# Attention products with each head in its own half of TensorE's rows

## Chip, cores and metric

One Trainium2 chip, all 8 cores. Every core runs the same program on its own two of the sixteen sequences and none talks to another. The metric is the device time in microseconds of the slowest core.

## What is computed

Two transformer layers on x of shape 16 x 256 x 128, fp32. The change touches the first attention only (16 heads of size 8):

```python
def _L0_attn_ref(x, Wq, bq, Wk, bk, Wv, bv, Wp, bp):      # x is layer-normed
    q, k, v = heads(Wq, bq), heads(Wk, bk), heads(Wv, bv)   # (N, 16, S, 8)
    att = jax.nn.softmax(jnp.einsum('nhsd,nhtd->nhst', q, k) * SCALE, axis=-1)
    y = jnp.einsum('nhst,nhtd->nhsd', att, v)
    return jnp.einsum('nsd,ed->nse', merge(y), Wp) + bp
x = x + _L0_attn_ref(_layernorm(x), ...)
x = x + _L0_ffn_ref(_layernorm(x), ...)
x = x + _L1_attn_ref(_layernorm(x), ...)                    # linear attention
x = x + _L1_ffn_ref(_layernorm(x), ...)                     # ternary weights, relu squared
```

## The kernel before

A core holds two sequences (n = 0, 1) of 256 tokens. q and k are kept in fp32 accuracy by splitting each into three bf16 parts (high, middle, low). The parts are written to DRAM (`qk_parts`, L348) and read back as *stacks* (`stack`, L367 to L376), so that 6 groups of 8 rows, 48 rows, hold the part products that a head needs. Heads go in pairs: head 2j has its rows at partitions 0 to 47 (`half` 0), head 2j+1 at 64 to 111 (`half` 1). `q_stack[n]` holds both halves of a pair in the same columns. `k_stack[n]` has a copy for each half in which the other head's rows are zero; memsets on POOL and VectorE (`set_q`, `set_k`) zero them. So a product contracts over all 128 rows and the zeros take the other head out.

For each head m a product of maxima (L903, `max_matmul`, two of 128 x 256 outputs) gives logits with queries on partitions. VectorE reduces them to negated row maxima (L682). For heads 0 to 9 of sequence 0 this product runs in fp32 from `q_direct` and `k_masked` instead (`DIRECT = 10`, L902), while the stacks travel. After every four heads (a group g) the maxima are split into two bf16 parts (L691, L696), transposed by TensorE (L941), copied by ScalarE to `neg_maxT` (four rows: two parts for each half) and sent by a DMA to rows 48 to 51 of `q_stack` (`send_max`, L382). The matching rows of `k_stack` are ones for the own half and zeros for the other (`face_max`, sent by `ones_for_max`, L365), so that the score product (L917, `score_matmul`, keys on partitions) comes out with the maximum subtracted. ScalarE takes its exponential (L565) and the product P·V (L956, eight fp32 products a head group and token tile pair, in column quarters) sums it up.

The order on all engines comes from one written plan (`plan`). In step s TensorE does, for t = 0, 1 in turn, the product of maxima of head s and the score product of head s - 13 (`LAG = 13`). Stages hang behind steps: rounding of the maxima 1 and 2 steps after a group's last head, `send_max` 4 after, P·V 2 and 4 steps after a score group. Steps 0 to 12 have maxima only, 13 to 31 both, 32 to 44 scores only, with the first sequence's tail (TAIL, L981 to L1071) in between. The second sequence's tail follows.

Both banks of a kind are rings of three (`RING = 3`): L903 of head m waits for the reduction of head m - 3, L917 of head e for the exponential of head e - 3. TensorE waits for `stack_in[n]` at head 10 and at head 16, and for `max_rows_in[g]` at the first score of each group.

SP's queue issues in this order: eight loads, the ones for sequence 0, twelve writes of parts, the ones for sequence 1, the four reads of stack 0, then copies of maxima and the four reads of stack 1 as the plan has them.

Of the kernel before, what the change touches and what calls it, by code (L numbers as in the profile page):

```python
# [25 lines left out]
F32 = mybir.dt.float32  # L26
BF16 = mybir.dt.bfloat16
# [5 lines left out]
P = 128  # L33
BANK = 512
D = 128
S = 256
# [3 lines left out]
PAIRS = H // 2  # L40
HID = 512
HC = HID // P
RK = 16
# [7 lines left out]
K_SLOTS = [slice(3, 6), slice(1, 3), slice(0, 1)]  # L51
GROUPS = 6
ROWS = GROUPS * DK
MAX_ROWS = slice(ROWS, ROWS + 4)
HALF = 64

GROUP = 4
# [17 lines left out]
W4_COLS = 657  # L75
# [4 lines left out]
RING = 3  # L80
# [50 lines left out]
def two_layer_kernel(nc, x, xT, w1, w2, w3, w4, ident_in, face_max, out):  # L131
    ctx = ExitStack()
    with ctx:
        def sb(name, shape, dt=F32):
            return ctx.enter_context(nc.sbuf_tensor(name, shape, dt))
# [4 lines left out]
        def sem(name):  # L140
            return ctx.enter_context(nc.semaphore(name))

        per_seq = range(N)
# [39 lines left out]
        parts = [sb(f"parts{n}", [P, 2, 3, S], BF16) for n in per_seq]  # L183
        rest = [sb(f"rest{n}", [P, 2, S]) for n in per_seq]
        q_stack = [sb(f"q_stack{n}", [P, PAIRS, S], BF16) for n in per_seq]
        k_stack = [sb(f"k_stack{n}", [P, 2, PAIRS, S], BF16) for n in per_seq]

        q_direct = sb("q_direct", [P, S])
        k_masked = sb("k_masked", [P, MASKED_RING, S])
# [7 lines left out]
        neg_maxT = sb("neg_maxT", [4, n_groups, GROUP // 2 * S], BF16)  # L197
# [31 lines left out]
        score_bank = [psum(f"score_bank{i}") for i in range(RING)]  # L229
# [17 lines left out]
        ident_in_sem, xT_in = sem("ident_in"), sem("xT_in")  # L247
        consts_made, blank_made = sem("consts_made"), sem("blank_made")
        ident_bf_made = sem("ident_bf_made")
        set_by_pool = [sem(f"set_by_pool{n}") for n in per_seq]  # L250
        set_by_dve = sem("set_by_dve")
        max_rows_in = [sem(f"max_rows_in{g}") for g in range(n_groups)]
        v_pads = sem("v_pads")
        ln_stats = {t: sem(f"ln_stats_{t}") for t in norms}
# [32 lines left out]

        PLAN = plan()
        PART_WRITES = 2 * 3
        STACK_READS = 5  # L290

        def w1c(name, width=P):
            return w1_sb[:, W1[name]:W1[name] + width]
# [7 lines left out]
        def tile_of(t, width=P):  # L301
            return slice(t * width, (t + 1) * width)
# [14 lines left out]
                        stages[name](n)  # L317


        def set_q(engine, n):  # L320
            return engine.memset(q_stack[n][:, :, :].bitcast(F32), 0.0)

        def set_k(engine, n, half):
            return engine.memset(k_stack[n][:, half].bitcast(F32), 0.0)

        POOL_SETS = [2, 3]
        DVE_SETS = 1

        block = ctx.enter_context(nc.Block())

        @block.sync
        def _(sp):
            sp.dma_start(x_sb[0][:, :, :], x[0]).then_inc(x_in[0], 16)
            sp.dma_start(w1_sb[:, :], w1).then_inc(w1_in, 16)
            sp.dma_start(ident[:, :], ident_in).then_inc(ident_in_sem, 16)
            sp.dma_start(x_sb[1][:, :, :], x[1]).then_inc(x_in[1], 16)
            sp.dma_start(w3_sb[:, :], w3).then_inc(w3_in, 16)
            sp.dma_start(w4_sb[:, :], w4).then_inc(w4_in, 16)
            sp.dma_start(w2_sb[:, :], w2).then_inc(w2_in, 16)
            sp.dma_start(xT_sb[:, :, :], xT).then_inc(xT_in, 16)  # L340

            def write_parts(n, part):

                for a, slots in enumerate((Q_SLOTS, K_SLOTS)):
                    sp.wait_ge((part_hi, part_mid, part_lo)[part], 2 * n + a + 1)
                    dst = parts_dram[n, slots[part], :, a, :].rearrange("g p s -> p g s")
                    src = parts[n][:, a, part:part + 1, :].broadcast_to(dst.shape)
                    sp.dma_start(dst, src).then_inc(parts_out[n], 16)  # L348

            def split(n):  # L350
                if n == 0:
                    ones_for_max(0)
                    for part in range(3):
                        write_parts(0, part)
                    write_parts(1, 0)
                else:
                    for part in range(1, 3):
                        write_parts(1, part)

            def ones_for_max(n):  # L360

                sp.wait_ge(set_by_pool[n], POOL_SETS[n])
                if n == 0:
                    sp.wait_ge(set_by_dve, DVE_SETS)
                sp.dma_start(k_stack[n][MAX_ROWS], face_max).then_inc(stack_in[n], 16)  # L365

            def stack(n):  # L367
                if n == 0:
                    ones_for_max(1)

                sp.wait_ge(parts_out[n], 16 * PART_WRITES)
                src = parts_dram[n].rearrange("g (d j h) a s -> a h (g d) j s", j=PAIRS, h=2)
                for half in range(2):
                    rows = slice(half * HALF, half * HALF + ROWS)
                    sp.dma_start(k_stack[n][rows, half], src[1, half]).then_inc(stack_in[n], 16)  # L375
                    sp.dma_start(q_stack[n][rows], src[0, half]).then_inc(stack_in[n], 16)  # L376

            def send_max(g):

                n, first = g // GROUPS_PER_SEQ, g % GROUPS_PER_SEQ * GROUP // 2  # L380
                sp.wait_ge(maxT_done, g + 1)
                sp.dma_start(q_stack[n][MAX_ROWS, first:first + GROUP // 2, :], neg_maxT[:, g, :]).then_inc(max_rows_in[g], 16)  # L382

            def store(n):
                sp.wait_ge(x4_done, TT * (n + 1))
                sp.dma_start(out[n], x4[n][:, :, :]).then_inc(out_done, 16)

            run_plan(stages={"split": split, "stack": stack, "send_max": send_max, "out": store})
            sp.wait_ge(out_done, 16 * N)

        @block.gpsimd
        def _(pool):
# [1 line left out]
            pool.memset(half_pow[:, :], -0.5).then_inc(consts_made, 1)  # L394
            pool.memset(minus_one[:, :], -1.0).then_inc(consts_made, 1)
            pool.wait_ge(consts_made, 2)

            def set_stacks(n, halves):
                set_q(pool, n).then_inc(set_by_pool[n], 1)
                for half in halves:  # L400
                    set_k(pool, n, half).then_inc(set_by_pool[n], 1)

            set_stacks(0, [0])

            def ones_beside_v(_):
                pool.wait_ge(v_pads, N)
# [57 lines left out]
            def apply(n):  # L464
                if n == 1:
                    pool.wait_ge(w1_in, 16)
                    pool.tensor_tensor(bk_masked[:, :], w1c("head_mask", H), w1c("bk", 1).broadcast_to([P, H]), ALU.mult).then_inc(bk_masked_done, 1)
                    for s in per_seq:
                        pool.memset(v_hat[s][:, :, :, :, :], 0.0).then_inc(v_pads, 1)
                    ones_beside_v(n)  # L470
                    set_stacks(1, [0, 1])

            def low_part(n):

# [127 lines left out]
        def _(dve):  # L602

            nc.vector.memset(blank[:, :].bitcast(F32), 0.0).then_inc(blank_made, 1)  # L604
            set_k(nc.vector, 0, 1).then_inc(set_by_dve, 1)

            def norm_stats(t, n, src, src_done):
                for i in range(TT):
# [211 lines left out]
        def _(pe):  # L820
# [68 lines left out]
            def max_matmul(m, t):  # L889
                n, j, half = head(m)  # L890
                if t == 0:
                    if m == 0:
                        pe.wait_ge(q_direct_done, 1)
                    if m < DIRECT:
                        pe.wait_ge(k_masked_done, m + 1)
                    if m in (DIRECT, H):
                        pe.wait_ge(stack_in[n], 16 * STACK_READS)
                    if m >= RING:
                        pe.wait_ge(max_done, m - RING + 1)
                out_cols = max_bank[m % RING][:, tile_of(t, S)]  # L900
                if m < DIRECT:
                    return nc.tensor.matmul(out_cols, q_direct[:, tile_of(t)], k_masked[:, m % MASKED_RING, :], start=True, stop=True)  # L902
                return nc.tensor.matmul(out_cols, q_stack[n][:, j, tile_of(t)], k_stack[n][:, half, j, :], start=True, stop=True)  # L903

            def score_matmul(e, t):
                n, j, half = head(e)
                if t == 0:
                    if e == 0:
                        pe.wait_ge(part_rest, 2 * N)
                        pe.wait_ge(centred_done, 2)  # L910
                        pe.wait_ge(fbv_done, 1)
                        pe.wait_ge(stack_in[0], 16 * STACK_READS)
                    if e % GROUP == 0:
                        pe.wait_ge(max_rows_in[e // GROUP], 16)
                    if e >= RING:
                        pe.wait_ge(exp_done, e - RING + 1)
                return nc.tensor.matmul(score_bank[e % RING][:, tile_of(t, S)], k_stack[n][:, half, j, tile_of(t)], q_stack[n][:, j, :],  # L917
                                        start=True, stop=True)

            def core(m, e):  # L920
# [153 lines left out]
def build_program():  # L1074
    nc = bass.Bass("TRN2", target_bir_lowering=False)
    shapes = {"x": (N, P, TT, D), "xT": (P, N, S), "w1": (P, W1_COLS), "w2": (P, W2_COLS), "w3": (P, W3_COLS),
              "w4": (RK, W4_COLS), "identity": (P, P), "face_max": (4, 2, PAIRS, S)}
# [49 lines left out]
```

## Time and profile before

| | us |
|---|---|
| median of 3 runs (lowest, highest) | 93.26 (92.47, 93.32) |
| profiled execution, span of the slowest core (core 1) | 91.3 |
| spans of the 8 cores in it | 88.6 to 91.3 |
| busy on that core: TensorE / VectorE / ScalarE / GpSimd | 74.8 / 58.4 / 41.9 / 31.1 |
| weight loads (beside the products) | 48.8 |

The span runs from the first to the last instruction of a core; the device time lies some 2 us above it. A product's duration in the trace is its latency with a modelled end, so the rate of products is read from their starts. PEld is the load of weights, which runs beside the products. PEclk is the granted clock of TensorE, 1.00 for 2.4 GHz and 0.50 for 1.2 GHz.

### The profile page before, as it was taken

Reading aid. Unit: us, or ns where it says so; the run is one execution under the profiler, and the core shown is the slowest. Engines: PE = TensorE matmul, PEld = TensorE weight load, DVE = VectorE, ACT = ScalarE, POOL = GpSimd, SP = SyncE. Lnnn points to the kernel's source line nnn. Section 1 sums busy time; section 2 is a strip of 40 time slices with the busy share of each in tenths; the row PEclk is TensorE's granted clock in tenths of the full one; section 3 lists DMA queues with packets and bytes.
Section 4 is the critical chain, followed back from the end, with each engine's and each line's share of the span. In section 5 each row is a group of like instructions: output and inputs, shape, how many; then the busy total and the mean of one; then the engine's idle time right before and its main releaser. Section 6 shows DMA issues by size and latency. Waiting matters only on the chain.

```text
span 91.3 us, 1947 instructions; the slowest of 8 cores (88.6 to 91.3 us)
## 1 busy us (share of the span) xinstructions
PE 74.8 (82%) x500; PEld 48.8 (53%) x500; DVE 58.4 (64%) x181; ACT 41.9 (46%) x95; POOL 31.1 (34%) x54
## 2 busy tenths in 40 slices
PE   2990099999990299999999979999999889697970
PEld 1320088868670157654455335744479577495860
DVE  4524826797662068799977770742971998985770
ACT  0007015878321032878768749586434363611510
POOL 5422993049400000005999995036000215000000
PEclk9999755799999755799999999999999999999999
DMA  0959922688399994000000000000000000001001
GB/s 15 205 148 293 289 97 86 202 216 158 100 129 170 151 148 48 4 2 2 11 2 1 0 2 0 9 4 0 0 0 7 0 0 0 0 7 57 0 0 57
DMA packets 7882, 5.98 MB, mean 65 GB/s; under 512 B 520, under 2 KB 7336, under 8 KB 7864
## 3 DMA queue, kind: packets, MB, share of 16 engines
q1 hardware_dynamic: 7872, 5.86, 30.3%
q8 instruction: 4, 0.07, 0.3%
q14 instruction: 6, 0.05, 0.2%
HBM read 3.99 MB, written 1.84 MB: 64 GB/s over the span
## 4 chain that ended last, share of the span: by engine, by line
PE 56%; DMA 12%; DVE 11%; SPq 7%; issue 6%; ACT 3%; POOL 1%; DVEq 1%; ACTq 0%; POOLq 0%
PE pv_bank L956 10%; PE score_bank L917 9%; PE max_bank L903 8%; DMA q_stack<-qk_parts 7%; DMA x_sb<-x 5%; SPq L348 3%; PE turn_max_bank L941 3%; PE max_bank L822 2%; DVE xn L636 2%; PE score_bank L832 2%; PE max_bank L1061 2%; PE max_bank L1006 2%; SPq L375 1%; PE pv_bank L822 1%; ACT parts L514 1%
## 5 line engine op out<-in xcount | busy, mean ns | idle before, releaser
L682 DVE TENSOR_REDUCE neg_max<-max_bank 128x2 f32<-128x512 f32 x32 | 21.7, 689 | 9.3 <-PE max_bank L903 6.8
L565 ACT ACTIVATE probs<-score_bank 128x512 f32<-128x512 f32 x32 | 18.2, 593 | 8.4 <-PE score_bank L917 8.3
L903 PE MATMUL max_bank<-k_stack,q_stack 128*128 128x256 bf16 x44 | 11.9, 313 | 3.9 <-DMA q_stack<-qk_parts 3.9
L917 PE MATMUL score_bank<-q_stack,k_stack 128*128 128x256 bf16 x64 | 14.7, 287 | 0.0
L956 PE MATMUL pv_bank<-probs,v_hat 128*32 128x256 f32 x128 | 10.0, 390 | 0.1
L902 PE MATMUL max_bank<-k_masked,q_direct 128*128 128x256 f32 x40 | 9.9, 394 | 0.2 <-ACT k_masked L525 0.2
L903 PEld LDWEIGHTS max_bank<-k_stack,q_stack 128*128 128x128 bf16 x44 | 4.5, 106 | 8.9 <-issue 7.7
L902 PEld LDWEIGHTS max_bank<-k_masked,q_direct 128*128 128x128 f32 x40 | 7.7, 201 | 1.7 <-issue 0.6
L917 PEld LDWEIGHTS score_bank<-q_stack,k_stack 128*128 128x128 bf16 x64 | 6.1, 102 | 2.3 <-issue 1.2
L500 ACT ACTIVATE neg_maxT<-turn_max_bank 4x512 bf16<-4x512 bf16 x8 | 4.6, 575 | 5.9 <-PE turn_max_bank L941 5.9
L429 POOL TENSOR_SCALAR row_scale<-abs_sum 128x4 f32<-128x4 f32 x1 | 0.3, 257 | 18.0 <-DVE abs_sum L675 18.0
L416 POOL TENSOR_TENSOR rstd_a<-var_eps_a,half_pow 128x2 f32<-128x2 f32 x4 | 2.8, 692 | 8.9 <-DVE var_eps_a L622 8.9
L964 PE MATMUL max_bank<-blank 128*128 128x512 bf16 x10 | 4.4, 626 | 1.6 <-DVE blank L604 1.6
L416 POOL TENSOR_TENSOR rstd_f<-var_eps_f,half_pow 128x2 f32<-128x2 f32 x2 | 1.4, 709 | 12.0 <-DVE var_eps_f L622 12.0
L441 POOL TENSOR_SCALAR tern_pos<-w_sb,half_scale,row_scale 128x128 f32<-128x128 f32 (+1 forms) x5 | 5.3, 1052 | 0.2 <-POOL neg_half L433 0.2
L442 POOL TENSOR_SCALAR tern_neg<-w_sb,neg_half,row_scale 128x128 f32<-128x128 f32 (+1 forms) x5 | 5.3, 1056 | 0.0
L956 PEld LDWEIGHTS pv_bank<-probs,v_hat 128*32 128x32 f32 x128 | 2.6, 108 | 3.8 <-issue 3.6
L822 PE MATMUL pv_bank<-ident,xn 128*128 128x128 f32 x2 | 0.7, 434 | 4.7 <-DVE xn L636 4.7
L500 ACT ACT_TABLE_LOAD x1 | 1.3, 1283 | 6.9 <-PE turn_max_bank L822 6.9
L525 ACT ACTIVATE k_masked<-score_bank,bk_masked,w_sb 128x256 f32<-128x256 f32 x8 | 4.0, 560 | 0.3 <-PE max_bank L902 0.3
L636 DVE TENSOR_SCALAR xn<-x_sb,mv_a,rstd_a 128x128 f32<-128x128 f32 x4 | 2.6, 1085 | 1.9 <-POOL rstd_a L416 1.9
L794 DVE TENSOR_TENSOR hid<-hid 128x256 f32<-128x256 f32 x8 | 3.2, 414 | 0.9 <-ACT hid L593 0.9
(219 smaller groups left out, 148.4 us busy)
## 6 DMA issues: line engine op xcount, KB each, us to landing
w_sb<-w SPq DMA_DIRECT2D x1, 904.0 KB, 8.6
qk_parts<-parts SPq DMA_DIRECT2D x4, 192.0 KB, 3.1
k_stack<-qk_parts SPq DMA_DIRECT2D x4, 192.0 KB
q_stack<-qk_parts SPq DMA_DIRECT2D x4, 192.0 KB
w_sb<-w SPq DMA_DIRECT2D x1, 512.0 KB, 6.5
qk_parts<-parts SPq DMA_DIRECT2D x4, 128.0 KB, 3.1
w_sb<-w SPq DMA_DIRECT2D x1, 266.0 KB, 3.0
x_sb<-x SPq DMA_DIRECT2D x2, 128.0 KB, 3.6
```

Of the source, the lines that this page charges most:

```text
L416: pool.tensor_tensor(rstd[t][n][:, :], var_eps[t][n][:, :], half_pow[:, :], ALU.pow).then_inc(ln_rstd[t], 1)
L441: pool.tensor_scalar(tern_pos[:, m, cols], src, half_scale[:, c:c + 1], row_scale[:, c:c + 1], ALU.is_gt, ALU.mult).then_inc(tern_signs, 1)
L442: pool.tensor_scalar(tern_neg[:, m, cols], src, neg_half[:, c:c + 1], row_scale[:, c:c + 1], ALU.is_lt, ALU.mult).then_inc(tern_signs, 1)
L500: nc.scalar.activation(dst, src, ACT.Copy).then_inc(signal, 1)
L565: nc.scalar.activation(probs[:, e % PROBS_RING, :], score_bank[e % RING][:, :], ACT.Exp, scale=SCALE).then_inc(exp_done, 1)
L636: nc.vector.tensor_scalar(xn[n][:, t, :], x_sb[n][:, t, :], mv["a0"][n][:, t, 0:1], rstd["a0"][n][:, t:t + 1], ALU.subtract, ALU.mult).the ...
L682: nc.vector.tensor_reduce(neg_max[:, m // GROUP, :, m % GROUP], max_bank[m % RING][:, :].rearrange("p (t s) -> p t s", t=TT), AX.X, ALU.ma ...
L902: return nc.tensor.matmul(out_cols, q_direct[:, tile_of(t)], k_masked[:, m % MASKED_RING, :], start=True, stop=True)
L903: return nc.tensor.matmul(out_cols, q_stack[n][:, j, tile_of(t)], k_stack[n][:, half, j, :], start=True, stop=True)
L917: return nc.tensor.matmul(score_bank[e % RING][:, tile_of(t, S)], k_stack[n][:, half, j, tile_of(t)], q_stack[n][:, j, :], start=True, sto ...
L956: ins = nc.tensor.matmul(pv_bank[32 * c:32 * c + 32, b * S:(b + 1) * S], v_hat[n][:, t, a, 4 * b + c, :], probs[:, (g * GROUP + c) % PROBS ...
L964: nc.tensor.matmul(prep_bank[0][:, :], blank[:, 0:P], blank[:, :], start=True, stop=True)
```

## The change

`k_stack` loses its axis for the half: each head's rows are at their own partitions only. Products take the partitions of one half: 48 rows for maxima (`product_rows`), 50 for scores (`all_rows`: 48 and 2 rows of maxima). All memsets of the stacks go, with their semaphores. The ones become `(2, PAIRS, S)` and are sent twice for each sequence, right behind the loads. A group's maxima go in two DMAs, two rows to each half, so TensorE waits for 32 instead of 16 on `max_rows_in`.

```diff
-MAX_ROWS = slice(ROWS, ROWS + 4)
+MAX_ROWS = 2
-        k_stack = [sb(f"k_stack{n}", [P, 2, PAIRS, S], BF16) for n in per_seq]
+        k_stack = [sb(f"k_stack{n}", [P, PAIRS, S], BF16) for n in per_seq]
-        STACK_READS = 5
+        STACK_READS = 6
+        def product_rows(half):
+            return slice(half * HALF, half * HALF + ROWS)
+        def max_rows(half):
+            return slice(half * HALF + ROWS, half * HALF + ROWS + MAX_ROWS)
+        def all_rows(half):
+            return slice(half * HALF, half * HALF + ROWS + MAX_ROWS)
@@ sync
+            def ones_for_max(n):
+                for half in range(2):
+                    sp.dma_start(k_stack[n][max_rows(half)], face_max).then_inc(stack_in[n], 16)
             sp.dma_start(xT_sb[:, :, :], xT).then_inc(xT_in, 16)
+            for n in per_seq:
+                ones_for_max(n)
@@ split
-                    ones_for_max(0)
@@ stack
-                if n == 0:
-                    ones_for_max(1)
-                    sp.dma_start(k_stack[n][rows, half], src[1, half]).then_inc(stack_in[n], 16)
+                    sp.dma_start(k_stack[n][rows], src[1, half]).then_inc(stack_in[n], 16)
@@ send_max
-                sp.dma_start(q_stack[n][MAX_ROWS, first:first + GROUP // 2, :], neg_maxT[:, g, :]).then_inc(max_rows_in[g], 16)
+                for half in range(2):
+                    sp.dma_start(q_stack[n][max_rows(half), first:first + GROUP // 2, :],
+                                 neg_maxT[MAX_ROWS * half:MAX_ROWS * (half + 1), g, :]).then_inc(max_rows_in[g], 16)
@@ gpsimd, vector
-            set_stacks(0, [0])
-                    set_stacks(1, [0, 1])
-            set_k(nc.vector, 0, 1).then_inc(set_by_dve, 1)
@@ tensor
-                return nc.tensor.matmul(out_cols, q_stack[n][:, j, tile_of(t)], k_stack[n][:, half, j, :], start=True, stop=True)
+                return nc.tensor.matmul(out_cols, q_stack[n][product_rows(half), j, tile_of(t)], k_stack[n][product_rows(half), j, :], start=True, stop=True)
-                        pe.wait_ge(max_rows_in[e // GROUP], 16)
+                        pe.wait_ge(max_rows_in[e // GROUP], 32)
-                return nc.tensor.matmul(score_bank[e % RING][:, tile_of(t, S)], k_stack[n][:, half, j, tile_of(t)], q_stack[n][:, j, :],
+                return nc.tensor.matmul(score_bank[e % RING][:, tile_of(t, S)], k_stack[n][all_rows(half), j, tile_of(t)], q_stack[n][all_rows(half), j, :],
```

## Rows read from the trace of the kernel before

**Rows 1.** Spans and mean granted clock of two cores of the same die.

```profile
core 1: 91.3 us, clock 0.925
core 2: 88.9 us, clock 0.981
```

**Rows 2.** Waits on core 1: us in total, times, the longest.

```profile
ACT probs L565 <- PE score_bank L917: 8.3, 13, 1.9
...
DVE neg_max L682 <- PE max_bank L903: 6.8, 10, 4.2
...
PE max_bank L903 <- DMA q_stack<-qk_parts: 3.9, 1, 3.9
```

**Rows 3.** Stretches: length, then busy (instructions) of each engine, PEclk, DMA, GB/s.

```profile
31.40:37.50 6.10, 6.08 (x30) 3.69 (x31) 4.18 (x10) 2.08 (x4) 0.00 (x0) 0.50 0.74 87
...
51.40:62.60 11.20, 10.49 (x108) 5.48 (x106) 5.67 (x25) 8.48 (x19) 5.65 (x6) 1.00 0.01 3
62.60:91.30 28.70, 23.57 (x156) 18.16 (x152) 19.37 (x80) 10.26 (x30) 3.43 (x7) 1.00 0.03 10
...
35.62:51.84 16.22, 16.15 (x155) 8.67 (x157) 14.27 (x30) 12.22 (x24) 9.66 (x14) 0.94 0.01 3
...
38.38:42.20 3.82, 3.75 (x40) 2.01 (x38) 3.82 (x9) 3.21 (x7) 0.36 (x2) 1.00 0.00 1
```

**Rows 4.** Timeline of all engines, 40.4 to 42 us: start, us, instruction.

```profile
40.44 0.39 PE L941 MATMUL turn_max_bank<-ident_bf,neg_max_parts 128*4 128x128 bf16 x4
...
40.98 0.27 PE L903 MATMUL max_bank<-k_stack,q_stack 128*128 128x256 bf16 x1
41.09 0.27 PE L917 MATMUL score_bank<-q_stack,k_stack 128*128 128x256 bf16 x1
41.10 0.57 ACT L500 ACTIVATE neg_maxT<-turn_max_bank 4x512 bf16<-4x512 bf16 x1
...
41.30 0.64 PE L956 MATMUL pv_bank<-probs,v_hat 128*32 128x256 f32 x8
...
41.99 0.27 PE L917 MATMUL score_bank<-q_stack,k_stack 128*128 128x256 bf16 x1
```

**Rows 5.** VectorE's timeline, then the chain that ended last, from 51 us.

```profile
51.15 0.69 DVE L682 TENSOR_REDUCE neg_max<-max_bank 128x2 f32<-128x512 f32 x1 [0.18 <-PE max_bank L903]
...
52.50 0.75 DVE L703 COPY yT_raw<-pv_bank 128x256 f32<-128x256 f32 x2 [0.23 <-PE pv_bank L956]
...
53.07 0.74 PE max_bank L822 x4
53.81 0.44 PE score_bank L917 x4
...
61.92 0.22 PE score_bank L917 x2
```

**Rows 6.** SP's queue: start, us, DMA issued; last the chain's DMA piece.

```profile
22.52 0.32 SPq L365 DMA_DIRECT2D k_stack<-face_max  x1
22.93 0.70 SPq L375 DMA_DIRECT2D k_stack<-qk_parts  x1
...
25.91 0.71 SPq L382 DMA_DIRECT2D q_stack<-neg_maxT  x1
...
38.66 0.63 SPq L382 DMA_DIRECT2D q_stack<-neg_maxT  x1
...
24.95 6.24 DMA q_stack<-qk_parts
```

**Rows 7.** The chain at 65 us: two products of 16 rows.

```profile
65.24 0.62 PE max_bank L873 x2
```

**Rows 8.** DMA issues with size and median us from issue to landing.

```profile
qk_parts<-parts SPq DMA_DIRECT2D x4, 64.0 KB, 3.0
out<-x SPq DMA_DIRECT2D x2, 128.0 KB, 1.7
```

**Rows 9.** GpSimd's memsets of k_stack: busy us, mean ns.

```profile
L324 POOL MEMSET k_stack<- 128x1024 f32 x3 | 2.8, 951 | 0.0
```

More of the change, by code:

```diff
@@ L249, in two_layer_kernel @@
         ident_bf_made = sem("ident_bf_made")
-        set_by_pool = [sem(f"set_by_pool{n}") for n in per_seq]
-        set_by_dve = sem("set_by_dve")
         max_rows_in = [sem(f"max_rows_in{g}") for g in range(n_groups)]
@@ L317, in run_plan @@
                         stages[name](n)
[L320 to L327, printed above, removed]
+        def product_rows(half):
[4 more added lines that the diff above has]
+            return slice(half * HALF, half * HALF + ROWS + MAX_ROWS)
         block = ctx.enter_context(nc.Block())
@@ L358, in split @@
                         write_parts(1, part)
-            def ones_for_max(n):
-                sp.wait_ge(set_by_pool[n], POOL_SETS[n])
-                if n == 0:
-                    sp.wait_ge(set_by_dve, DVE_SETS)
-                sp.dma_start(k_stack[n][MAX_ROWS], face_max).then_inc(stack_in[n], 16)
             def stack(n):
-                if n == 0:
-                    ones_for_max(1)
                 sp.wait_ge(parts_out[n], 16 * PART_WRITES)
@@ L373, in stack @@
                 for half in range(2):
-                    rows = slice(half * HALF, half * HALF + ROWS)
-                    sp.dma_start(k_stack[n][rows, half], src[1, half]).then_inc(stack_in[n], 16)
+                    rows = product_rows(half)
+                    sp.dma_start(k_stack[n][rows], src[1, half]).then_inc(stack_in[n], 16)
                     sp.dma_start(q_stack[n][rows], src[0, half]).then_inc(stack_in[n], 16)
@@ L396, in _ @@
             pool.wait_ge(consts_made, 2)
[L398 to L401, printed above, removed]
-            set_stacks(0, [0])
             def ones_beside_v(_):
@@ L1076, in build_program @@
     shapes = {"x": (N, P, TT, D), "xT": (P, N, S), "w1": (P, W1_COLS), "w2": (P, W2_COLS), "w3": (P, W3_COLS),
-              "w4": (RK, W4_COLS), "identity": (P, P), "face_max": (4, 2, PAIRS, S)}
+              "w4": (RK, W4_COLS), "identity": (P, P), "face_max": (MAX_ROWS, PAIRS, S)}
     ins = [nc.dram_tensor(name, shape, BF16 if name == "face_max" else F32, kind="ExternalInput").ap() for name, shape in shapes.items()]
@@ L1106 @@
     mask = np.concatenate([np.repeat(own_head, DK, axis=1), own_head], axis=1).astype(np.float32)
-    face_max = np.broadcast_to((np.arange(4)[:, None] // 2 == np.arange(2))[:, :, None, None], (4, 2, PAIRS, S)).astype(mybir.dt.np(BF16))
+    face_max = np.ones((MAX_ROWS, PAIRS, S), dtype=mybir.dt.np(BF16))
     disha = a["L0_ffn_disha"]
```

## Prediction

> **What bounds the kernel now.** I read the spans of all cores first. The profiled core 1 is the slowest, 91.3 us at a mean clock of 0.925; core 2 of the same die, at 0.981, is 2.4 us shorter [rows 1], so the clock is worth up to that and the work the rest. Next I read the table of waits, and then the busy time by stretch, because the share over the whole span mixes three different kernels.
>
> The waits [rows 2] name three places. TensorE stands 3.9 us at the first bf16 product of maxima (L903) until the stacks land. VectorE waits 6.8 us, in ten waits, for L903, and ScalarE 8.3 us for the score products (L917). One wait of VectorE's ten is the DMA wait at second hand; the rest, and all of ScalarE's, say that from 31 us on TensorE is what the others wait for.
>
> The stretches [rows 3] confirm it. From 35.62 to 51.84 us (from the reduction of head 13 to the end of that of head 31) TensorE is busy 16.15 of 16.22 us, VectorE 14.27, ScalarE 12.22. Products of maxima of head m and of scores of head m-13 alternate there. From 51.4 to 62.6 only scores are left, between the first sequence's tail stages: TensorE 10.49 of 11.20, VectorE 5.67, ScalarE 8.48. After 62.6 comes the second sequence's tail, with none of the changed products in it.
>
> How fast a product goes is to be read from starts, since ends are modelled. L903 starts at 40.98 and L917 at 41.09: one product of 256 columns per 0.11 us, with no gap [rows 4]. They alternate in every step of heads 13 to 31, 19 steps of four products, 0.43 us a step, beside which a reduction of VectorE takes 0.69 us [rows 5].
>
> **The change, part by part.**
>
> *Rows.* A product keeps its 256 columns and its load of 128 columns, and has 48 or 50 rows. By itself that saves nothing that a row shows. But m and m-13 differ by an odd number, so in a step the maxima lie in one half of the array's rows and the scores in the other, with different PSUM banks. Two products in separate parts of the array can run together if the array takes them so. The nearest row is a column form: eight P·V products (L956) in separate column quarters start at 41.30 and are over when the next step starts, about 0.57 us, 0.07 each [rows 4]; they have the same 256 columns, in fp32, and still cost less than a full-array bf16 product's 0.11. So separate parts do run together here, and I take a pair at one pitch of 0.11. Bounds: 0.11 for two, or 0.11 for each as now.
>
> The Trainium skill (TensorE: Matmul & The Clock Gate, Part 3, The mechanism) says the same of rows: tiles in different row groups run concurrently, with starts some 4 ns apart. No row of this trace shows it for rows; by it, too, a pair costs one pitch.
>
> *Paired stretch, heads 13 to 31.* About 17 steps lie in 35.62 to 51.84; each loses two pitches: 17 x 0.21 = 3.6 us, so TensorE's 16.15 falls to about 12.5, below VectorE's 14.27. VectorE is next, and what can be had is its idle time, 16.22 - 14.27 = 1.95 us. It can be full: from 38.38 to 42.20 it is busy 3.82 of 3.82 [rows 3]. I leave it 0.1 us a group of four heads and take **-1.5**; bounds 0 (no pairing) and -1.95.
>
> *Hand-over to the tail of sequence 0.* The last reduction starts at 51.15 and ends at 51.84; yT_raw starts at 52.50 because P·V comes late, and the turn on TensorE at 53.07 [rows 5]. That is 1.23 us, of which VectorE needs 0.16 for the rounding, 0.1 to start and some 0.57 from yT_raw to the turn, 0.83. With TensorE ahead the P·V group is no longer late: **-0.4**; bounds 0 and -0.5.
>
> *Start of the bf16 products.* SP's queue issues the ones for sequence 1 at 22.52 ahead of the first stack read at 22.93 [rows 6]; now they go out with the loads. The reads are issued 0.41 earlier, the last of the four lands at 31.18 (24.95 + 6.24, same rows) and TensorE starts then. **-0.41**; bounds 0 (the 16 DMA engines are the limit and the start doesn't count) and -1.0: group 0's second copy of maxima, 0.6 us of SP, holds the reads of sequence 1 back, and the first four meet less traffic. Those later reads are needed at head 16, near 37.7, and DMA has gone quiet by about 35, so two microseconds cover the 0.6.
>
> Heads 10 to 12 have no scores beside them. The middle two of the four products of heads 10 and 11 lie in different halves, worth 0.2 at the low clock there (PEclk 0.50 [rows 3]); two new changes of form around v(1) take it back: 0, within 0.2 either way.
>
> *Changes of form.* Before, scores and the fp32 128-row products of the tail are one form. Now each switch is one more. The price from column forms: L917 at 41.09, L956 at 41.30, 0.21 where the pitch is 0.11, so 0.10 extra [rows 4]. From a 16-row form: two fp32 products of 256 columns (L873) hold 0.62 us before L875 [rows 7]; at two bf16 pitches each they would take 0.43, so 0.19. In the scores-only stretch I count seven new switches, from the turn before 53.81 to the one before 61.92 [rows 5]: 0.7 us at 0.10, 1.3 at 0.19. Against it, three runs of four scores hold two heads of opposite halves, whose middle products can overlap: 3 x 0.11 = 0.3. I take 0.10, since scores are a form of full columns and most switches of this stretch are of that kind: **+0.4**; bounds 0 and +1.3. In the paired stretch the switches to P·V and to the transposes are there already.
>
> The Trainium skill (TensorEngine Tiling (Array Packing), Key Properties) speaks against the change here: "Changing tiling mode (not just tile) drains the TensorE". A drain is the part of a product behind its streaming, 0.27 - 0.11 = 0.16 us [rows 4], seven of them 1.1 us; the total would be 0.4 us worse than mine.
>
> *Copies of the maxima.* Each group's becomes two DMAs, the second about 0.63 us later [rows 6]. In group 2 the issue is at 38.66 and its first score at 41.99 [rows 4, 6], 3.33 us, which shrinks to about 2.7 when six steps take 0.1 less each. The copy needs 0.63 and a landing: the shortest here is 1.7 us (the output), others 3.0 [rows 8]. At 1.7 there is 0.4 to spare: 0; at 3.0 see the rivals. Nothing else of SP's waits behind it then.
>
> *Memsets.* Three of 0.951 us on k_stack [rows 9], two more on q_stack and one on VectorE go. They ran at 1.3 to 3.2 and 11.7 to 14.5 us, where POOL's next wanted result came at 4.5 and 19.6, and VectorE waited for x: 0. The four small early DMAs take about 2 us of SP before 7.5; its next issue is at 14.3: 0.
>
> **Sum:** -1.5 - 0.4 - 0.41 + 0.4 = -1.9. Span 91.3 - 1.9 = 89.4. The median of the runs is 93.26, 2.0 above the profiled span; I add that back: 91.3 us, -2.1%. Differences under 1% count as no change, about what a measurement can tell.
>
> **Rivals.**
>
> *No pairing (0.18).* The array takes row halves one after the other. For it: no row of before shows two row halves together; against it: the column quarters. Then -0.41 and seven switches +0.7: 93.6, with 0.19 each 94.2.
>
> *Copies late (0.12).* A landing of 3.0 us makes six steps wait for 1.23 (from the transposes at 40.44 to the end of the copy, 41.67 [rows 4]) + 0.06 + 0.63 + 3.0 = 4.9 us, 3.3 a group, where VectorE needs 3.1 and today's is 3.5. The paired gain falls from 1.5 to 1.0: 91.9. No wait for it shows now, which doesn't exclude 3.0.
>
> *The clock falls (0.08), slower.* With less to do TensorE may be granted 1.2 GHz, as from 31.4 to 37.5 (PEclk 0.50), behind a wait for DMA. A group at that clock needs twice its streaming: 1.7 paired products, 2.0 P·V, 0.7 transposes and switches, 4.4 us against 3.1. One low stretch of 6.8 us (an estimate, the 6.1 seen and its lead-in) in the paired part costs 2.0, giving 93.4; in the scores-only stretch, where TensorE binds, half of it, 3.4: 94.8. It decides from some 6 us on. Against it: from 62.6 on TensorE is busy 23.57 of 28.70, 82%, at 1.00 [rows 3]; paired it would be 86%.
>
> *Loads show (0.05), slower.* If a half can't take weights while it streams, the load of about 0.10 stands open in same-half runs, 26 score products in the last stretch: +2.6, the pairing gains nothing: 96.
>
> **Chances.** The forecast has 0.57, with its own range 90.0 to 92.5. The four rivals reach 91.9 to 96. The range 90.1 to 93.8 leaves out about 0.2. Faster by over 1% (under 92.3): most of forecast and late copies, 0.62; within 1%: most of no pairing, a mild clock loss and the forecast's rim, 0.26; slower 0.12.
>
> **What would show it.** Starts of L903 and its neighbour L917 almost together; VectorE idle under 0.6 us in the stretch from head 13 to 31, which shrinks from 16.2 to near 14.7; the first L903 at about 31.0; gaps of 0.1 at each switch after 52 us; no wait of L917 on the copies; PEclk 1.00 through the scores. I am wrong if starts stay 0.11 apart, if switches cost 0.2 or more, or if the clock row shows a new low.

## The result: slower, and the profile after

| | before | after |
|---|---|---|
| median, us (lowest, highest) | 93.25 (92.47, 93.32) | 99.51 (97.54, 101.43) |
| ratio, 95% interval | | 1.050 [1.041, 1.060] |
| spans of the 8 cores, profiled execution | 88.6 to 91.3 | 87.7 to 95.9 |
| median of those spans | 90.0 | 88.6 |

The ratios here and below compare the faster executions alone, without those in which a die ran longer at a lower clock, which is why 1.050 is less than the quotient of the medians, and where too few are left no ratio stands. The profiled execution of after took 97.54 us, against the forecast of 91.3. The spans of two cores of after beside rows 1:

```profile
core 1: 95.9 us, clock 0.840
...
core 3: 88.1 us, clock 0.903
```

Seven of the eight cores lie between 87.7 and 90.2 us: the middle core has gained 1.4 us. One core is 6 us behind, and the metric is the slowest. Core 3 shows what the change does undisturbed, core 1 what it can set off. The granted clock in the page of after (core 1), a digit for each fortieth of the span:

```profile
PEclk9996559999999555555999955557999999999999
```

After the DMA wait (the first 6s and 5s are an early one) there are two low stretches: 31.6 to 45.2 us, then 55.5 to 65.7. The first is on all eight cores of after and lasts 10.2 to 13.7 us; before it lasted 3.4 to 6.8. Only core 1 has the second. Windows of after, core 1, columns as in rows 3 (the first is the paired stretch, reduction of head 13 to that of head 31):

```profile
34.43:50.57 16.14, 15.80 (x156) 5.86 (x154) 14.07 (x31) 12.51 (x24) 10.20 (x14) 0.67 0.01 3
...
52.90:54.90 2.00, 0.42 (x8) 0.02 (x1) 2.00 (x5) 1.01 (x2) 1.28 (x2) 1.00 0.00 1
55.50:65.70 10.20, 10.20 (x64) 4.46 (x62) 3.26 (x16) 4.56 (x10) 1.49 (x3) 0.50 0.01 4
54.90:67.64 12.74, 12.73 (x81) 5.47 (x81) 3.32 (x17) 6.67 (x15) 2.24 (x4) 0.60 0.01 3
31.60:45.20 13.60, 13.32 (x100) 5.34 (x99) 10.96 (x25) 8.76 (x17) 4.83 (x9) 0.50 0.18 25
```

The same for core 3 of after:

```profile
31.60:41.80 10.20, 9.92 (x76) 4.30 (x76) 8.91 (x22) 6.72 (x14) 2.55 (x6) 0.50 0.18 24
51.45:59.67 8.22, 8.22 (x81) 3.78 (x81) 3.17 (x16) 6.57 (x17) 3.00 (x4) 1.00 0.02 5
33.32:48.67 15.35, 14.95 (x156) 5.73 (x154) 13.93 (x31) 12.39 (x24) 9.42 (x14) 0.72 0.01 3
```

The 81 TensorE instructions from the turn of `y` to the second sequence's tail take 8.22 us on core 3 and 12.74 on core 1: 4.5 us for the low clock. Ahead of it, from 52.90 to 54.90, TensorE does 0.42 us of work. Core 1's timeline shows why:

```profile
51.66 0.74 PE L808 MATMUL max_bank<-ident,yT_raw 128*128 128x128 f32 x4 [0.71 <-DVE yT_raw L689]
51.69 2.48 POOL L433 TENSOR_TENSOR tern<-tern_pos,tern_neg 128x512 f32<-128x512 f32 x2
51.77 2.44 DVE L682 TENSOR_TENSOR neg_max_parts<-neg_max,neg_max_parts 128x8 bf16<-128x8 f32 x1
...
54.12 0.36 DVE L696 RECIPROCAL inv_den<-max_bank 128x16 f32<-128x16 f32 x2
```

L682 (`rest_max`, the low part of the last group's maxima) has 8 elements a partition. Here it ends with GpSimd's two ternary subtractions, after 2.44 us. On core 3 it lasts:

```profile
49.90 0.15 DVE L682 TENSOR_TENSOR neg_max_parts<-neg_max,neg_max_parts 128x8 bf16<-128x8 f32 x1
```

There the subtraction starts 0.68 us later. The reciprocals behind L682 on core 1, and the turn of `y` that needs them, wait. I call this the *collision*. Before, on core 1, the two were as near:

```profile
53.17 0.16 DVE L696 TENSOR_TENSOR neg_max_parts<-neg_max,neg_max_parts 128x8 bf16<-128x8 f32 x1
53.52 2.50 POOL L445 TENSOR_TENSOR tern<-tern_pos,tern_neg 128x512 f32<-128x512 f32 x2
```

The subtraction starts 0.35 us after the difference starts, 0.2 after it ends; on all eight cores of before this is 0.32 to 0.36. In after the lead varies from core to core between -0.08 and 1.09 us.

Core 1 is 7.8 us longer than core 3: 1.6 from the turn of `yT_raw` to that of `y` (3.24 against 1.65), 4.5 among the scores, 0.8 in the paired stretch (16.14 against 15.35), 1.1 before it, and -0.2 over what is left.

### The profile page after: what moved, and what is told of

It reads as the page before. It is cut to its first block, busy times and chain, and to the rows that moved or that the text cites. A ratio compares the mean times of both kernels' runs of the same rounds, so it can differ in the third digit from the quotient of the medians.

```text
span 95.9 us, 1948 instructions; the slowest of 8 cores (87.7 to 95.9 us)
## 1 busy us (share of the span) xinstructions
PE 77.0 (80%) x500; PEld 45.2 (47%) x500; DVE 59.2 (62%) x180; ACT 42.5 (44%) x95; POOL 26.5 (28%) x49
## 4 chain that ended last, share of the span: by engine, by line
PE 56%; DMA 11%; DVE 11%; SPq 8%; issue 8%; ACT 1%; DVEq 1%; POOL 1%; ACTq 0%; POOLq 0%
PE pv_bank L942 12%; PE max_bank L889 7%; DMA q_stack<-qk_parts 7%; PE score_bank L903 6%; SPq L352 5%; DMA x_sb<-x 5%; PE turn_max_bank L927 3%; PE max_bank L808 3%; DVE xn L622 2%; PE score_bank L818 2%; PE max_bank L1047 2%; PE max_bank L992 2%; SPq L368 1%; PE pv_bank L808 1%; PE max_bank L976 1%
## 5 line engine op out<-in xcount | busy, mean ns | idle before, releaser
L552 ACT ACTIVATE probs<-score_bank 128x512 f32<-128x512 f32 x32 | 18.0, 596 | 12.6 <-PE score_bank L903 12.5
L903 PE MATMUL score_bank<-q_stack,k_stack 50*128 50x256 bf16 x64 | 13.9, 356 | 0.0
L942 PE MATMUL pv_bank<-probs,v_hat 128*32 128x256 f32 x128 | 13.1, 498 | 0.2
L889 PE MATMUL max_bank<-k_stack,q_stack 48*128 48x256 bf16 x44 | 10.0, 353 | 3.7 <-DMA q_stack<-qk_parts 3.7
L889 PEld LDWEIGHTS max_bank<-k_stack,q_stack 48*128 48x128 bf16 x44 | 3.6, 110 | 10.2 <-issue 9.8
L888 PEld LDWEIGHTS max_bank<-k_masked,q_direct 128*128 128x128 f32 x40 | 7.2, 190 | 2.6 <-issue 1.7
L903 PEld LDWEIGHTS score_bank<-q_stack,k_stack 50*128 50x128 bf16 x64 | 4.4, 107 | 3.8 <-issue 3.2
L950 PE MATMUL max_bank<-blank 128*128 128x512 bf16 x10 | 3.6, 532 | 1.6 <-DVE blank L591 1.6
L927 PE MATMUL turn_max_bank<-ident_bf,neg_max_parts 128*4 128x128 bf16 x32 | 3.9, 259 | 0.2 <-DVE neg_max_parts L682 0.2
```

What stands on the lines that cost most here:

```text
L552: nc.scalar.activation(probs[:, e % PROBS_RING, :], score_bank[e % RING][:, :], ACT.Exp, scale=SCALE).then_inc(exp_done, 1)
L889: return nc.tensor.matmul(out_cols, q_stack[n][product_rows(half), j, tile_of(t)], k_stack[n][product_rows(half), j, :], start=True, stop= ...
L927: ins = nc.tensor.transpose(bank[0:4, tile_of(TT * j + t)], neg_max_parts[:, g, t, j].rearrange("p h a -> p (h a)"), ident_bf[:, :])
L942: ins = nc.tensor.matmul(pv_bank[32 * c:32 * c + 32, b * S:(b + 1) * S], v_hat[n][:, t, a, 4 * b + c, :], probs[:, (g * GROUP + c) % PROBS ...
```

## Experiments

In each edit the kernel after is the base for names that begin with a_, the kernel before for b_. Each result stands beside runs of the kernel before on the same chip.

### Is it the collision?

*a_pool_waits.* GpSimd's two subtractions wait for the last difference, so the two can't overlap. *b_pool* is the same edit on before, *b_collide* forces the collision on before.

```diff
 a_pool_waits, b_pool (gpsimd)
+                pool.wait_ge(max_lo, n_groups)
                 for m in range(2):
                     pool.wait_ge(tern_signs, 2 * (HC + m))
 b_collide (vector, rest_max)
                 dve.wait_ge(max_hi, g + 1)
+                if g == n_groups - 1:
+                    dve.wait_ge(tern_signs, 2 * (HC + 1))
```

> The changed kernel with one wait added: GpSimd starts its two ternary subtractions (L433 of the changed kernel) only when VectorE's last small difference of maxima (L682) is done. Theory 1, collision: the 5% come from the cores on which that difference (0.16 us elsewhere) starts inside the subtraction and takes 2.44 us, leaves TensorE idle and is followed by a second low clock among the scores. Without it the slowest core should be near the others of the changed kernel, span 90 to 91 and time 91 to 92.5 us, ratio 0.975 to 0.995 to the kernel before, and no core with a second low stretch. Theory 2, row forms: the low clock comes because products of 48 rows count as less work for the array, collision or not; then low stretches among the scores stay, and the time stays at 97 to 100.

> The kernel before with one wait added: VectorE's last small difference of maxima waits until GpSimd has done its last comparison, so that it starts together with GpSimd's subtraction (some 0.4 us later than it would). Theory 1: the difference takes 2.4 us instead of 0.16 on every core, 2.7 us more in all, TensorE stands 2 to 2.5 us and some cores then show a low clock among the scores: 96 to 99 us. Theory 2 (rows alone): only the delay counts, under 3 us, with the clock at 1.00 after it: 93.5 to 95.5.

> The kernel before with the GpSimd wait alone, the control. VectorE's difference there ends 0.2 us before GpSimd's subtraction starts on all eight cores, so the wait is met: no change, 92.5 to 93.5 us.

| | median, us (lowest, highest) | before beside it | ratio [95%] |
|---|---|---|---|
| a_pool_waits | 93.81 (91.79, 94.45) | 92.66 | |
| b_collide | 96.81 (96.12, 97.35) | 92.66 | 1.045 [1.036, 1.055] |
| b_pool | 93.15 (92.55, 94.87) | 93.03 | 1.002 [0.997, 1.008] |

b_collide, timeline of core 1:

```profile
53.47 2.50 POOL L445 TENSOR_TENSOR tern<-tern_pos,tern_neg 128x512 f32<-128x512 f32 x2
53.61 2.39 DVE L698 TENSOR_TENSOR neg_max_parts<-neg_max,neg_max_parts 128x8 bf16<-128x8 f32 x1 [0.41 <-POOL tern_neg L442]
...
56.70 0.50 PE L824 MATMUL max_bank<-ident,y 128*128 128x128 f32 x2 [1.94 <-DVE y L715]
```

A difference of 0.16 us takes 2.39, TensorE stands 1.94, and six cores then have a low clock of 3.4 us among the scores. So a collision alone makes a kernel with 128-row products 4.5% slower (some 0.5 us of it is the wait that forces it), and after without this collision is back at 91.8 to 94.5, around the time of before. It does not become faster: 10.2 to 13.7 us of low clock behind the DMA wait are still there.

### Is the low clock due to the DMA wait, or to the pairing?

*a_fill* and *b_fill* keep TensorE busy in that wait with 15 products of zeros over 128 rows and 512 columns. *a_lag12* and *b_lag12* make the lag even, so that the neighbours in program order lie in the same half; I meant this to undo the pairing alone.

```diff
 a_fill, b_fill
+                    if m == DIRECT:
+                        pe.wait_ge(max_done, DIRECT - 1)
+                        idle_products(FILL)
 a_lag12, b_lag12
-LAG = 13
+LAG = 12
```

a_fill and a_lag12 (and all a_ kernels below but the two named there) keep the wait of a_pool_waits.

> The changed kernel with the GpSimd wait and 15 products of zeros (128 rows, 512 columns, some 3.3 us) on TensorE while it waits for the stacks. If the low clock is only the echo of the DMA wait, it vanishes on most cores, the paired stretch runs at 2.4 GHz throughout and the time is 90 to 91.5. If products of 48 rows can't hold the clock by themselves, a low stretch comes all the same, later, and the time stays at 91.5 to 94.

> The kernel before with the same 15 products in the DMA wait. Its low clock from 31 us (3.4 to 6.8 us) should vanish; unpaired products bind there, so up to 2.5 us on the cores that had 6.8: 90.5 to 92 us. Under both theories the clock then holds to the end, as 128-row products keep it.

> The changed kernel with the GpSimd wait and LAG = 12 in place of 13: maxima and scores of a step are then in the same half of the rows, so no two products run together, all else equal. If the long low clock after the DMA wait (10 to 14 us where the kernel before has 3.4 to 6.8) comes from TensorE having idle time, it should shrink to 3.4 to 6.8 us again, and TensorE be busy over 97% of the stretch from head 13 to 31, at one product per 0.11 us; time 92.5 to 94.5 us. If it comes from the forms of 48 and 50 rows, the low clock stays at 10 us and over though TensorE is busy all the time, and the time is 95 us or more, since at half the clock unpaired products bind.

> The kernel before with LAG = 12, the control of the run with the changed kernel at LAG = 12. One step fewer ahead of the tail, but the last step's scores were covered by the tail before: 92.5 to 93.5 us, low clock after the DMA wait as before, 3.4 to 6.8 us. All theories agree here.

| | median, us (lowest, highest) | before beside it | ratio [95%] |
|---|---|---|---|
| a_fill | 93.12 (91.88, 94.62) | 93.03 | |
| b_fill | 92.34 (91.97, 95.28) | 93.03 | 0.992 [0.987, 0.996] |
| a_lag12 | 108.68 (105.45, 109.07) | 92.66 | |
| b_lag12 | 104.95 (104.81, 105.25) | 92.66 | 1.135 [1.127, 1.143] |

The filling answers a part. In b_fill no core has a low clock between 18 and 86 us and the kernel gains 0.8%. In a_fill it doesn't fall in the wait either, but on seven of eight cores it falls some 4 us behind it, at 35.5 to 37.5, for 3.4 to 10.2 us, with TensorE at work. The wait causes the low clock of before; the products in halves bring one of their own.

The lag missed its purpose. b_lag12 loses 12 us against before and a_lag12 15 against a_pool_waits; why is open. And a_lag12 doesn't undo the pairing. Its timeline on core 0 (PE only):

```profile
34.00 0.40 PE L890 MATMUL max_bank<-k_stack,q_stack 48*128 48x256 bf16 x2
34.19 0.43 PE L904 MATMUL score_bank<-q_stack,k_stack 50*128 50x256 bf16 x2
34.40 0.43 PE L890 MATMUL max_bank<-k_stack,q_stack 48*128 48x256 bf16 x2
34.61 0.43 PE L904 MATMUL score_bank<-q_stack,k_stack 50*128 50x256 bf16 x2
34.83 0.42 PE L890 MATMUL max_bank<-k_stack,q_stack 48*128 48x256 bf16 x1
```

Each row with x2 stands for products of both heads: the next head's first product, in the other half and four products later in program order, starts 13 ns after this head's. (Of the two pairs of L890 only the one at 34.40 raises the semaphore that ends a head, so the pair at 34.00 is two first products.) The two halves ran as two streams, each in its own order. The Trainium skill (TensorE: Matmul & The Clock Gate, Part 3, The mechanism) has TensorE start and end its products in program order; in this trace that holds within a half and not across the two.

### Idle time, or rows?

In *a_onehalf* every changed product takes the rows of half 0, so nothing can pair (odd heads compute the wrong head's logits). *a_64rows* lets each product take all 64 rows of its half; the spare rows are zeroed by three memsets on GpSimd and one on VectorE, ahead of the ones. *a_onehalf64* is both edits (odd heads wrong again).

```diff
 a_onehalf, a_onehalf64
-                return nc.tensor.matmul(out_cols, q_stack[n][product_rows(half), j, tile_of(t)], k_stack[n][product_rows(half), j, :], start=True, stop=True)
+                return nc.tensor.matmul(out_cols, q_stack[n][product_rows(0), j, tile_of(t)], k_stack[n][product_rows(0), j, :], start=True, stop=True)
...
 (all_rows(half) becomes all_rows(0) in the score product in the same way)
 a_64rows, a_onehalf64: product_rows and all_rows
+            return slice(half * HALF, (half + 1) * HALF)
 (gpsimd; the same for k_stack[1] on VectorE; SP waits for all four)
+            for n in per_seq:
+                pool.memset(q_stack[n][:, :, :].bitcast(F32), 0.0).then_inc(set_by_pool, 1)
+            pool.memset(k_stack[0][:, :, :].bitcast(F32), 0.0).then_inc(set_by_pool, 1)
```

> The changed kernel with the GpSimd wait, and with every product of maxima and scores taken from the first half of the rows: odd heads repeat the even ones, so what is left out is the odd heads' own logits. Forms (48 and 50 rows) and counts stay, but no two products can run together. Theory idle: the long low clock after the DMA wait comes from pairing, which leaves TensorE less to do; then it falls back to 3.4 to 6.8 us as in the kernel before and the time is 92.5 to 94. Theory rows: a product of 48 rows weighs less with the clock's monitor whether paired or not; then the low clock lasts 10 us or more on most cores though TensorE never idles, a low clock now binds fully, and the time is 96 to 102.

> The changed kernel with the GpSimd wait, all 64 rows of a half in each product instead of 48 and 50, and the spare rows zeroed once at the start by memsets on GpSimd and VectorE. Columns, pairing and the result are the same. If the clock's monitor weighs the rows that a product uses, a pair now fills the array's 128 rows and the low clock after the DMA wait shrinks from 10.2 to 13.6 us to 3.4 to 6.8 us on most cores; the time is 91 to 92.5. If the number of rows inside a half doesn't matter, the low clock is as long as before this edit and the time 92 to 94.

> As the run with all products in the first half (odd heads repeat the even ones), but with 64 rows a product. If what counts is the rows in use at a time, 64 rows one after the other still don't hold the clock: low for over 30 us, 105 to 114 us. If 64 rows in themselves pass a bar that 48 and 50 miss, paired or not, the low clock is 3.4 to 10 us and the time 92 to 96, which is then the price of products that run one by one.

| | median, us (lowest, highest) | before beside it | ratio [95%] |
|---|---|---|---|
| a_onehalf | 113.53 (112.77, 114.98) | 93.03 | |
| a_64rows | 91.11 (90.09, 94.38) | 92.97 | 0.973 [0.964, 0.982] |
| a_onehalf64 | 112.42 (111.15, 113.85) | 93.28 | |

Windows of a_onehalf, core 0:

```profile
34.00:50.00 16.00, 16.00 (x91) 7.20 (x90) 9.45 (x20) 8.32 (x15) 9.23 (x13) 0.50 0.01 2
31.70:82.90 51.20, 50.49 (x266) 21.65 (x265) 22.05 (x60) 23.18 (x44) 16.11 (x20) 0.50 0.04 6
```

TensorE is busy 50.49 of 51.20 us, and the clock stays at 1.2 GHz for all of them; on the eight cores it is low for 41 to 55 us. Before, where the products have 128 rows, TensorE just as full has 0.94 [rows 3]. The products are as many and as wide and only their rows differ, so idle time doesn't explain it. Nor do the empty rows of one product. Window of a_onehalf64, core 0:

```profile
34.00:50.00 16.00, 16.00 (x91) 7.20 (x90) 9.54 (x20) 8.44 (x15) 9.10 (x13) 0.50 0.01 2
```

Half the array in full use gives the same in this window; over the eight cores the low clock lasts 37.5 to 51.2 us. What orders these kernels is how many rows work at the same time. The low stretch behind the DMA wait lasts 3.4 to 6.8 us at 128 rows, 3.4 to 10.2 (mostly 6.8) with pairs of 64, 10.2 to 13.7 with pairs of 48 and 50 (17.1 on one core of a_again, below), and 37.5 to 55 with one half alone. a_64rows is also the first kernel that beats both: 2.7% below before.

### Can the clock be kept, and what is the pairing worth then?

*a_64rows_fill* is a_64rows with the filling. *a_keep512* is a_fill with one product of zeros over 128 rows and 512 columns ahead of each odd head's maxima from head 11 on; *a_keep256* has 256 columns there. *a_64_fill_keep* is all of it.

```diff
+                    if m > DIRECT and m % 2:
+                        nc.tensor.matmul(max_bank[m % RING][:, 0:KEEP], blank[:, 0:P], blank[:, 0:KEEP], start=True, stop=True)
```

> The same with the 15 products of zeros in the DMA wait. If 64 rows weigh enough, the clock never falls after 17 us: 90 to 91.5. If not, the low stretch appears at 35 to 37 us as it did without the spare rows: 91.5 to 93.5.

> The changed kernel with the GpSimd wait, the 15 products of zeros in the DMA wait and one more product of zeros over all 128 rows and 512 columns ahead of each odd head's maxima from head 11 on. It costs TensorE some 0.3 us for every two heads, so that it and VectorE are both full. If 128-row products hold the clock, no core shows a low stretch between 17 and 88 us, and the time is 90.5 to 92; if the clock falls all the same, 93 or more.

> As the last, with 256 columns: 0.2 us for every two heads. If the monitor only needs some full-row work, this is the better one, 90 to 91.5; if it weighs rows times time, the low stretch comes back on part of the cores, 91.5 to 93.5.

> The changed kernel with the GpSimd wait, 64 rows, the products of zeros in the DMA wait and the 512-column ones at odd heads together. With 64 rows and the first alone the low clock is down to 3.4 us on three of eight cores, so little is left to gain and the last edit costs 0.3 us for two heads: 90.3 to 91.3, no better than either. A gain to under 90 would mean that the last 3.4 us stretches bind.

| | median, us (lowest, highest) | before beside it | ratio [95%] |
|---|---|---|---|
| a_64rows_fill | 90.61 (89.99, 91.14) | 92.97 | 0.973 [0.966, 0.980] |
| a_keep512 | 90.63 (90.44, 90.94) | 92.97 | 0.972 [0.966, 0.977] |
| a_keep256 | 93.11 (91.29, 93.47) | 92.97 | |
| a_64_fill_keep | 90.51 (89.91, 90.62) | 93.28 | 0.973 [0.967, 0.980] |

The page of a_keep512:

```profile
span 89.3 us, 2002 instructions; the slowest of 8 cores (86.8 to 89.3 us)
...
PEclk9997556999999999999999999999999999999999
```

No core has a low clock between 18 and 87 us, and the change has become a gain of 2.8% with the 48 and 50 rows that it was written with. a_keep256 has low stretches back on some cores (35.6 to 42.5 on one, 3.4 us near 50 on two). The paired stretch of a_64rows_fill on core 4, at full clock throughout:

```profile
33.77:47.98 14.21, 12.07 (x154) 4.92 (x150) 13.87 (x31) 12.30 (x24) 8.12 (x13) 1.00 0.02 5
```

16.22 us before, 14.21 here: TensorE down to 12.07, VectorE busy 13.87 and now the bound. Doing both buys nothing more: either keeps the clock, but for 3.4 us on three cores of a_64rows_fill, and then VectorE sets the time.

### Which comes first, clock or collision?

*a_64rows_nowait* is a_64rows without GpSimd's wait, *a_again* is the kernel after, unchanged.

> The changed kernel with 64 rows a product but without the GpSimd wait, so that the collision can happen while the clock is better held. If the collision is a matter of timing (GpSimd's subtraction starts before VectorE's difference where the low clock delays TensorE after GpSimd's chain has begun), cores with a shorter low clock meet it less: 91 to 95 us, some runs with a core at 91 or over. If it strikes as often and is what costs, 96 to 98. If the wait was never needed, 90 to 91.3, as with the wait.

> The changed kernel as it is, beside the others on the same chip: 96 to 100 us, at least one core at 94 or over in each run, with VectorE's last small difference at 2.4 us on such a core. If on this chip it comes out within 1 us of the version with the GpSimd wait (93.8), the collision is not what makes the 5%.

a_64rows_nowait: 90.62 us (90.09, 93.51) beside 93.28, ratio 0.972 [0.963, 0.981]. With nothing that forbids it, no core has a collision: the difference is over 1.2 to 2.0 us before the subtraction starts, on all eight. a_again: 96.45 us (94.49, 101.8). Core 7 has the collision (2.26 us), and core 6 has it in another form: there the subtraction meets the rounding of the same maxima (L677), which takes 1.81 us for 0.17 and ends with it, and `yT_raw` and TensorE wait behind it:

```profile
50.20 2.49 POOL L433 TENSOR_TENSOR tern<-tern_pos,tern_neg 128x512 f32<-128x512 f32 x2
...
50.91 1.81 DVE L677 CAST neg_max_parts<-neg_max 128x8 bf16<-128x8 f32 x1
...
53.19 0.74 PE L808 MATMUL max_bank<-ident,yT_raw 128*128 128x128 f32 x4 [2.16 <-DVE yT_raw L689]
```

Cores 2 and 5 have a second low stretch without either. Windows of core 2 of a_again, and its difference and subtraction:

```profile
47.50:51.40 3.90, 2.54 (x28) 1.11 (x26) 3.54 (x9) 2.13 (x4) 3.90 (x2) 1.00 0.01 2
51.40:58.20 6.80, 6.80 (x40) 3.18 (x41) 1.21 (x6) 3.23 (x7) 2.52 (x3) 0.50 0.02 5
...
50.74 0.15 DVE L682 TENSOR_TENSOR neg_max_parts<-neg_max,neg_max_parts 128x8 bf16<-128x8 f32 x1
51.42 2.50 POOL L433 TENSOR_TENSOR tern<-tern_pos,tern_neg 128x512 f32<-128x512 f32 x2
```

So the lost clock comes first. GpSimd's ternary chain is released by VectorE (`abs_sum`), and from its first instruction to the subtraction it takes 11.7 to 11.8 us on every core of before, after, a_again and a_64rows_nowait. On core 1 of after it starts at

```profile
39.95 0.26 POOL L417 TENSOR_SCALAR row_scale<-abs_sum 128x4 f32<-128x4 f32 x1 [16.76 <-DVE abs_sum L661]
```

while the clock there is low until 45.2. From that start on a low clock delays TensorE and VectorE and not GpSimd. In before the clock is back on all eight cores before the chain starts. On the 16 cores of after and a_again the low clock outlasts the start by 1.1 to 3.8 us on thirteen, none of which has a collision, and by 5.3, 5.7 and 8.6 us on the three that have one. The hand-over with its thin work for TensorE (2.54 of 3.90 us) is then a second place where the clock can go, with a collision or without.

## Why the prediction was wrong, step by step

The step that failed is the clock. The sum has no term for it, every term being priced at the clock of before, and the rival *The clock falls* was held at 0.08 because the tail keeps its clock at 82% busy. That compared busy time with busy time. The tail's products are over 128 rows or run in column quarters; the changed ones use 48 to 98 of them. Behind the DMA wait TensorE was as busy as before (13.32 of 13.60 us on core 1) but on fewer rows, and stayed at 1.2 GHz for 10.2 to 13.7 us on all eight cores where it had for 3.4 to 6.8. The rival had the direction, and its price for a stretch in the scores, +3.4, is near the 4.5 of core 1; it took one stretch where core 1 had two, and had no reason for the second.

- **Rows (a pair at one pitch): held.** L889 and L903 start together on core 3 of after:

```profile
41.90 0.28 PE L889 MATMUL max_bank<-k_stack,q_stack 48*128 48x256 bf16 x1
41.91 0.28 PE L903 MATMUL score_bank<-q_stack,k_stack 50*128 50x256 bf16 x1
42.02 0.27 PE L889 MATMUL max_bank<-k_stack,q_stack 48*128 48x256 bf16 x1
42.02 0.27 PE L903 MATMUL score_bank<-q_stack,k_stack 50*128 50x256 bf16 x1
```

  Pairs start within 10 ns, one each 0.11 to 0.12 us. *No pairing* and *Loads show* fall.
- **Paired stretch (-1.5): -0.1 on core 1** (16.22 to 16.14), -0.9 on core 3, and -2.0 at full clock (a_64rows_fill). TensorE at 12.07 there answers to the 12.5 worked out. The sum's working was right and its clock wasn't.
- **Hand-over (-0.4): -0.14** (1.09 for 1.23), and it missed what cost most. The step followed VectorE's row alone and never asked what GpSimd does in those microseconds: the subtraction stood 0.2 us behind the difference in the trace of before. The collision costs 1.6 us on core 1, and the low clock comes behind it as on six of eight cores of b_collide. It hangs on the clock in turn: where the low stretch ends before the chain starts (seven cores of a_64rows_nowait), the pairing puts the difference 2.2 us ahead of the subtraction instead of 0.35.
- **Start (-0.41): -0.84.** The first L889 starts at 30.59 for 31.43; the reads are issued 0.99 earlier, more than the 0.41 of the ones.
- **Changes of form (+0.4): +0.23** on core 3, from the turn of `yT_raw` to the second tail (49.80 to 59.67, before 53.07 to 62.71). In its chain of waits:

```profile
49.80 0.74 PE max_bank L808 x4
...
54.43 0.33 PE score_bank L903 x4
...
55.33 0.32 PE score_bank L903 x2
55.65 0.64 PE max_bank L982 x4
...
57.19 0.33 PE score_bank L903 x4
...
58.42 0.37 PE max_bank L808 x2
...
59.67 1.49 PE max_bank L992 x4
```

  The same of before, core 1:

```profile
59.03 0.45 PE max_bank L996 x4
...
60.26 0.54 PE score_bank L917 x4
...
61.70 0.22 PE max_bank L822 x2
```

  Two score products behind a tail product take 0.32 where they took 0.22 [rows 5]: 0.10 a switch, as taken. A switch back costs more: the fp32 products behind scores take 0.64 for 0.45 and 0.37 for 0.22, so 0.19 and 0.15. Of the seven switches five are of the first kind: 0.84 in all, for the 0.7 of the sum. Against it, a run of four scores saves more than the one pitch that the sum gave it: on core 3 they start at 54.37, 54.37, 54.49 and 54.49, two pairs, so 0.33 with its switch for 0.44 [rows 5], and 0.33 for 0.54 where the switch was there before. That is 0.21 a run and 0.63 in all, for 0.3; the balance is the measured +0.2. The Trainium skill (TensorEngine Tiling (Array Packing), Key Properties) has a change of mode drain the array; the 0.16 that I would have charged for this lies between the two prices.
- **Copies of the maxima (0): held.** The one DMA that TensorE waits for is the stack's. *Copies late* falls. **Memsets (0):** nothing in the trace waits where they were; a_64rows has four of them back and is faster.

In sum, core 1 of after is 6.5 us above the 89.4 forecast: +1.4 in the paired stretch, +0.3 in the hand-over, -0.4 by the start, -0.35 in heads 10 to 12, and +5.6 behind the turn of `yT_raw`. The collision (1.6) and the clock behind it (4.5), both taken against core 3, are more than all of the 5.6.

Open: how the 5% splits between collision and second low stretch in the executions without a trace, where one core at 95.8 to 99.1 sets the time too; why the clock fell on cores 2 and 5 of a_again and not on their neighbours (on both, GpSimd's comparisons hold VectorE's small operations twice, for 0.64 to 0.76 us each, and so long twice on no core that kept its clock there; that this is the cause isn't shown); and whether the maxima could go back to one DMA, which wasn't tried.

## What to carry to other kernels

Before products are narrowed to fewer rows to save TensorE's time, price the clock as well as the pitch: look at every stretch where the narrowed products run alone or behind a wait, and give the spare rows zeros (64 rows a half here, free, and 2.7% faster than before) rather than leave them out. Read one core's gain beside the slowest core's time. And where a stage is moved by a microsecond, look at what GpSimd runs beside VectorE's small operations there.

## What the runs showed of the hardware

- With products over the rows of one half, TensorE stayed at 1.2 GHz for 41 to 55 us (busy 50.49 of 51.20 on core 0) with 48 and 50 of the 64 rows, and for 37.5 to 51 with all 64. Pairs of 48 and 50 rows had 1.2 GHz for 10.2 to 13.7 us behind the DMA wait, pairs of 64 (a_64rows) for 3.4 to 10.2, and with the wait filled and a 128-row product of zeros every second head (a_keep512) no core had it between 18 and 87 us.
- A VectorE difference of 8 elements a partition took 2.26 to 2.44 us for 0.16 when GpSimd's pair of 512-element subtractions (2.5 us) started 0.08 to 0.26 us before it, and a rounding to bf16 of as many elements 1.81 for 0.17. The Trainium skill (SBUF — State Buffer, Who interferes with whom) has a VectorE instruction with two SBUF inputs, as L682 is, contend with a GpSimd instruction that reads SBUF for a lock that whoever is first keeps for its whole instruction; here the difference was held through both subtractions, not only the one of about 1.25 us that it met.
- Products in two row halves can run out of program order, four products apart (a_lag12).
- At 2.4 GHz a change from the tail's fp32 128-row products to products of one row half cost 0.10 us, and the change back 0.15 to 0.19.
